# Moving the value rows' load to a later place in its body's queue order

### What does this kernel compute?

```python
attn = softmax(q k^T + qL[bucket(j-i)] + kL[bucket(i-j)]^T)
out  = einsum('bhij,bhjd->bhid', attn, v)
# attn summed by bucket of distance (63 buckets), times the table of value rows
S    = segment_sum(attn by (i, j), bucket(j - i), 63)
out  = out + einsum('inbh,hnd->bhid', S, rpe_v_table)
```

### What does the change do?

In each body the load of the value rows is issued after the three loads of the near operands and ahead of the keys' loads, in place of first. Its waits, its source, its size and its readers stay as they are.

```diff
             def iteration(i, c, peeled):
                 h = 4 * i + c
                 on = lambda n: (not peeled) or 0 <= c + n < HEADS
-                if on(-1) and fresh(h - 1):
-                    wait(sp, y_psum, h - 1)
-                    own = toe_d[bass.ds(place(h - 1)[1], 1), 0:SPAN, :].rearrange("a v d -> a (v d)")
-                    sp.dma_start(TOE[:, :, :].rearrange("p a b -> p (a b)"),
-                                 rows(own, own.offset, [[HD, P], [1, SPAN * HD]])).then_inc(toe_in, 16)
                 if on(3):
                     sp.wait_ge(dq_out, 16 * (h + 4))
                     wait(sp, aj_parts, h + 3)
...
                     for part in range(3):
                         sp.dma_start(WTb[TILE * part:TILE * part + TILE, t % 3, :, :, :].rearrange("p s j n -> p s (j n)"),
                                      shear(t % 2, part)).then_inc(wt_in[t % 3], 16)
+                if on(-1) and fresh(h - 1):
+                    wait(sp, y_psum, h - 1)
+                    own = toe_d[bass.ds(place(h - 1)[1], 1), 0:SPAN, :].rearrange("a v d -> a (v d)")
+                    sp.dma_start(TOE[:, :, :].rearrange("p a b -> p (a b)"),
+                                 rows(own, own.offset, [[HD, P], [1, SPAN * HD]])).then_inc(toe_in, 16)
                 if on(4):
                     load_keys(h + 4)
```

### What did one profiled run look like?

The page is one execution under the profiler, slowest core; times in us unless marked ns, Lnnn a source line. Parts: engine busy times, 40 slices in busy tenths (PEclk is TensorE's granted clock), DMA queues, the critical chain, the costliest instruction groups (busy, mean ns, idle before and its releaser), DMA issues. The chain is left out here.

```text
span 1500.6 us, 75221 instructions
## 1 busy us (share of the span) xinstructions
PE 1317.9 (88%) x32698; PEld 919.7 (61%) x32698; DVE 992.7 (66%) x2077; ACT 792.3 (53%) x1408; POOL 799.4 (53%) x1000
## 2 busy tenths in 40 slices
PE   2785489989999898998989899999999999999987
PEld 1352246666666666666668666666666666666655
DVE  7684277777777777777644466666666666666752
ACT  1342236656666565565642265666656666566644
POOL 3453444544454454445545356766666666666633
PEclk9898579999999999999985599999999999999989
DMA  4544565666666656655556367667667666666542
GB/s 98 140 143 141 161 189 183 208 197 196 193 186 192 193 178 182 179 179 171 155 177 171 98 185 199 194 195 199 196 177 202 195 197 196 179 196 198 152 106 58
DMA packets 167209, 260.10 MB, mean 173 GB/s; under 512 B 33980, under 2 KB 89397, under 8 KB 166886
## 3 DMA queue, kind: packets, MB, share of 16 engines
q1 hardware_dynamic: 155414, 248.46, 54.3%
q0 software_dynamic: 11472, 6.83, 3.5%
HBM read 145.14 MB, written 112.37 MB: 172 GB/s over the span
## 5 line engine op out<-in xcount | busy, mean ns | idle before, releaser
L1430 DVE TRANSPOSE_TENSOR_REDUCE tops<-PS 128x16 f32<-128x512 f32 x1024 | 692.6, 703 | 286.1 <-PE PS L721 274.3
L1120 ACT ACTIVATE PT<-PS 128x512 f32<-128x512 f32 x1024 | 584.5, 596 | 410.8 <-PE PS L721 403.4
L721 PE MATMUL PS<-Qs,Ks 73*32 73x512 bf16 (+28 forms) x11904 | 665.1, 322 | 29.9 <-issue 11.2
L721 PEld LDWEIGHTS PS<-Qs,Ks 73*32 73x32 bf16 (+1 forms) x11904 | 330.1, 98 | 196.7 <-issue 39.1
L721 PE MATMUL PS<-PT,Vst 128*9 128x256 f32 (+7 forms) x7552 | 352.3, 287 | 28.6 <-issue 27.7
L721 PE MATMUL PS<-WT,eye 96*32 96x96 bf16 (+2 forms) x4352 | 307.3, 207 | 0.5 <-issue 0.5
L721 PEld LDWEIGHTS PS<-PT,Vst 128*9 128x9 f32 x7552 | 192.2, 91 | 100.6 <-issue 40.2
L640 POOL COPY WP<-PT 128x768 f32<-128x768 f32 x128 | 118.4, 925 | 228.3 <-ACT PT L1120 163.4
L721 PEld LDWEIGHTS PS<-WT,eye 96*32 96x32 bf16 x4352 | 197.0, 99 | 21.5 <-issue 1.7
L675 POOL TENSOR_TENSOR dq_s<-dq_s,ajp 128x508 f32<-128x508 f32 x128 | 145.1, 1156 | 0.0
L628 POOL DMA_INDIRECT acc_d<-XNA,tok_i x64 | 100.9, 1576 | 75.8 <-DMA acc_d<-XNA,tok_i 62.1
(11 more groups left out here) (200 smaller groups left out, 1134.8 us busy)
## 6 DMA issues: line engine op xcount, KB each, us to landing
aj_d<-ajp SPq DMA_DIRECT2D x64, 768.0 KB
WT<-aj_d SPq DMA_DIRECT2D x192, 256.0 KB, 4.2
dq_d<-dq_e SPq DMA_DIRECT2D x64, 512.0 KB, 3.0
dq_s<-dq_d SPq DMA_DIRECT2D x64, 512.0 KB, 5.6
TOE<-toe_d SPq DMA_DIRECT2D x33, 768.0 KB, 6.4
q_stack<-PT SPq DMA_DIRECT2D x24, 256.0 KB, 2.5
Qs<-q_stack SPq DMA_DIRECT2D x64, 96.0 KB
Ks<-k_stack SPq DMA_DIRECT2D x64, 96.0 KB
```

Of the source, the lines that this page charges most:

```text
L721: return pe.matmul(o, l, r, start=start, stop=stop, skip_group_check=True)
L1120: act.activation(PT[:, TILE + N * J + 512 * half:TILE + N * J + 512 * half + 512], PS[:, 2 + u % 2, :], ACT.Exp).then_inc(s2_read, 1)
L1430: dve.tensor_reduce(tops[:, (h + 1) % 2, 16 * (s % 2):16 * (s % 2) + 16, s // 2], PS[:, s % 2, :].rearrange("p (c i) -> p c i", i=TILE), A ...
```

### How long did it take before?

| | us |
|---|---|
| median of 3 runs | 1496.84 (1495.9 to 1505.3) |
| profiled execution, its own time | 1502.38 |
| span of the profiled execution | 1500.6 |
| TensorE busy | 1317.9 (88%) |
| VectorE busy | 992.7 (66%) |
| ScalarE busy | 792.3 (53%) |
| GpSimd busy | 799.4 (53%) |

### Faster or slower?

Run time went up by 3.9%.

The changed kernel takes 1556.58 us (median of 4 runs, 1547.71 to 1562.24) where the kernel before, timed again beside it, takes 1501.07 us. The ratio is 1.0394 (95% interval 1.0343 to 1.0446): slower by almost 4%. Where the executions of one kernel lie more than 1.5% apart, ratios here compare the faster ones alone, while the time given is the median of all.

The account below looks back on a forecast made before the run. TensorE was taken to bound the heads; swapped waits in late bodies (plus 6 us) and added waits in early ones (plus 5 us) made it slower by about 11 us: 1508 us, between 1482 and 1534.

Parts of the forecast that it names:

- the old wait: In the heads, TensorE waits for the skewed products queued behind the value rows: 16.3 us in 14 late bodies, 3.3 in 4 early.
- The sum: Adding up the heads' bodies: 16 late ones swap 1.2 us for about 1.6, some 13 early add 0.4; about 11 us slower.
- the time of the transfer: Value rows' load at the new place, issue to landing: estimated 7.0 us, against 6.0 to 7.0 at the old place.
- the time that is left before TensorE needs the rows: From the value rows' new issue near 914.0 us to TensorE's first use of them: 5.4 to 6.6 us.
- 0.4 us each in some 13 early bodies, 5 us: Early half of the heads: little old wait to win, so 0.4 us is added in each of some 13 bodies, plus 5 us.
- The late term: Late half of the heads: in 16 bodies the old wait of 1.2 us is swapped for about 1.6, plus 6 us.
- The other side, 1483 us: If the load takes only 6 us at the new place, it lands within its slack and most of the old wait is saved.

### Why was the prediction wrong?

**The direction was right, the size was not.** The prediction was 1508 us, within 1482 to 1534, as a gain given away and a little more, and it gave 0.40 to slower by over 1%. Measured were 1556.58 against 1501.07 us.

**What held: the old wait and its removal.** The prediction said that TensorE waits for the skewed products because their load follows the value rows' load, mostly in the late half, and that some 20 us could be won. The changed kernel has that wait once in the late half, 0.7 us. (The sum took 1.2 us in each of 16 late bodies, 19 us, where its own row had 16.3 us in 14.) With the value rows' load put directly behind the skewed products' load, and not at the new place, the kernel took 1472.32 us, 29 us less than before.

**What held: the time of the transfer.** The prediction took 7.0 us from issue to landing at the new place. The median was 6.6 us.

**What failed: the time that is left before TensorE needs the rows.** The prediction gave 6.6 us, less the 1.2 us of the old wait in late bodies. It read that from one body, that of 903 us, which had been picked for its long wait of 2.28 us. That very wait moves the near term away from the loads' issue: without it 4.4 us are left in that body, not 5.4. In the kernel before, from the end of the near operands' issue to the first matmul on the value rows, the median over 12 early bodies is 4.8 us and over 15 late ones 5.1 us; 6.7 us is the fourth longest of the late ones. Two plain ones in the timeline of the kernel before, the first from the early and the second from the late half:

```profile
562.64 1.91 SPq L500 DMA_DIRECT2D WT<-aj_d  x3
...
568.79 0.88 PE L721 MATMUL PS<-WP,TOE 128*32 128x32 f32 x68
...
1172.01 2.30 SPq L500 DMA_DIRECT2D WT<-aj_d  x3
...
1178.47 0.72 PE L721 MATMUL PS<-WP,TOE 128*32 128x32 f32 x62
```

The issue ends at 564.55 and 1174.31, so 4.2 us are left in each. In the changed kernel itself the time from the load's issue until TensorE was ready for the rows has a median of 4.6 us over 29 bodies. With a slack of 4 to 5 us and a load of 6.6 us, a wait of about 2 us follows in every body, where the prediction had 0.4 us in early and 1.6 us in late ones. Measured: 73.3 us in 31 bodies, 2.4 us each. The term "0.4 us each in some 13 early bodies, 5 us" was 28.6 us. The late term, "1.2 us swapped for about 1.6, 6 us", was 25 us: 39.2 us of new wait in 16 bodies for 14.1 us of old wait saved.

**What was left out: the clock.** The prediction added waits alone. Behind a stop of 2.3 us the granted clock fell from 1.00 to 0.50 (2.4 to 1.2 GHz) and stayed there for about 3 us. TensorE was busy 17.0 us longer for the same matmuls, 23.9 us longer in the heads alone. Halving the load's bytes cut the wait by 35.8 us, but the time by 60; TensorE's busy time in the heads fell by 31.2 us with it. The page "TensorE: Matmul & The Clock Gate" of the Trainium skill, Part 1, says that a gate sets the array's clock by how busy the engine has been; the trace agrees, with 0.50 behind the wait and 1.00 again by 988 us in that body.

**The main cause.** The value rows' load is issued 4 to 5 us before TensorE needs it and takes 6.6 us; TensorE, which bounds this part, stands 73.3 us for it and then works for a while at half its clock. With the rows loaded only twice, the kernel took 1466.89 us; with every load made, but next to the skewed products' load, 1472.32 us; issued about 1.1 us later than in the changed kernel, 1576.82 us. So the excess hangs on this load, and on its place more than on its bytes. The rival, that the near operands' loads ahead of it make it slow, is at most a small part: issued ahead of them the load landed 0.5 us sooner after its issue. The other rival, the stores that also come later, is out by TensorE's waits: the one for the skewed products, which are read back from those stores, fell from 42.2 to 20.2 us, with 0.7 us in the late half, and none for the near operands appeared.

**The other side, 1483 us, did not come.** It needed a load of 6.0 us and a slack of 5.4 to 6.6 us; the load took 6.6 us, and the slack was 4 to 5 us.

### What carries over to other kernels?

Before a load is moved later, take the time from its new issue to its first use in every repetition, and use the median; a body picked for a long wait overstates it, as the wait itself is in it. Price a new stop of the bounding engine at more than its length: here stops of about 2.4 us also took the clock down, while stops of about 1.2 us, with half the bytes loaded, mostly did not. If two loads compete, let the one with the nearer deadline go first, but right next to the other: here swapping the value rows' and the skewed products' loads gave 1.5%, moving the value rows' load some 10 us away cost 4%.

### What did the runs show of the hardware?

TensorE can stop with no semaphore to wait for, at a fixed place of its instruction stream. With the value rows' load issued ahead of the near operands' loads it stopped inside the near term 38 times, 52.7 us in all and up to 3.2 us, at the 83rd matmul of 96; the kernel before stops at the same place for 15.3 us. With 120 instructions put in ahead, the stop came at the 23rd. Each of the 38 stops ended 1.2 to 1.6 us after a 16 KB packet of the instruction queue had landed, so TensorE was waiting for instructions. Such a stop is listed as "issue", which hides it among harmless ones. Why the packet came late is not shown; the transfer engines were full ahead of the stop looked at (1056 to 1060 us: 97.9% by the kernel's own transfers). The page "Runtime: NRT & Kernel Launch" of the Trainium skill, Instruction fetch mechanics, says that each engine streams its instructions in 16 KiB blocks of 256 through a transfer queue of its own, and that the cost of a boundary is "mostly hidden". The trace agrees on the blocks, with 264 packets and 4.33 MB in that queue: by the page's 256 an estimate of 67,600 instructions, where TensorE ran 65,396 matmuls and weight loads. That the cost is mostly hidden does not hold here, with 52.7 us at one place of the stream.

The value rows' load of 768 KB took a median of 6.6 us to land at the new place, and one of 384 KB 5.4 us: halving the bytes of a load among others took off 1.2 us, and the rest stayed.
